# One-bank maxima on VectorE, and maxima moved to the query rows by DMA, in a two-layer gated cross-attention kernel

## The diff under test

Every maximum bank is reduced by an instruction of its own. GpSimd cuts the 4 joined maxima per query block in two parts (`high`, `low`) in columns of a 32-column tile; VectorE transposes that tile in 32x32 blocks, two groups after the maxima are joined, and four DMAs (one per block of 32 partitions, on the SyncE queue) write the two rows of the query tile. The turning matmuls on TensorE and the copy on ScalarE are gone, and the first score matmul of a step waits for the DMAs. 15 items (not 12) of step n+2 run during step n, and the one burst with four items is the third, not the ninth. In `load_heads` the four DMAs are issued ahead of the fourth group of keys.

```diff
@@ -69,13 +69,14 @@
 NPAIR = HALF // P
 NM = KCH * NPAIR
 MW = 494
-AHEAD = 12
+AHEAD = 15
 BURST = 3
 NB = NT // BURST
 VH = 2 * H
-FULL_BURST = 8
-ROWS_AT = 16
-MPARTS = 3
+FULL_BURST = 2
+ROWS_GROUP = 3
+TURN_AFTER = 2
+SQUARE = 32
 FREE_AT = (NM - AHEAD) // BURST
 K_GROUPS = [(0, 3), (3, 6), (6, 9), (9, KCH)]
 UPPER = 6
@@ -112,13 +113,11 @@
 def item_groups():
 
     out, i = [], 0
-    for k, burst in enumerate(BURSTS):
+    for burst in BURSTS:
         left = len(burst)
-        first = k >= len(FIRST_ITEMS) // 2
         while left:
-            two = left > 1 and not first and i % MB != MB - 1 and ITEMS[i][0] == ITEMS[i + 1][0]
-            out.append((i, 2 if two else 1))
-            i, left, first = i + out[-1][1], left - out[-1][1], False
+            out.append((i, 1))
+            i, left = i + 1, left - 1
     return out
 
 
@@ -128,13 +127,10 @@
 
 def score_bursts(n):
 
-    steps = [[("score", n, BURST * b + i) for i in range(BURST)] for b in range(NB)]
-    if n + 1 < VH:
-        steps[ROWS_AT - 1].append(("rows", n + 1, 0))
-    return steps
-
-
-SCORES = [("rows", 0, 0)] + [u for n in range(VH) for step in score_bursts(n) for u in step]
+    return [[("score", n, BURST * b + i) for i in range(BURST)] for b in range(NB)]
+
+
+SCORES = [u for n in range(VH) for step in score_bursts(n) for u in step]
 SCORE_AT = {u: n for n, u in enumerate(SCORES)}
 
 
@@ -208,9 +204,8 @@
         o_raw = sb("o_raw", [P, QGW])
         m_part = sb("m_part", [P, 2, NM])
         m_neg = sb("m_neg", [P, 2, NPAIR])
-        m_left = sb("m_left", [P, 2, NPAIR])
-        m_cut = sb("m_cut", [P, NPAIR, MPARTS], BF16)
-        ident_b = sb("ident_b", [P, P], BF16)
+        m_hl = sb("m_hl", [P, 2, SQUARE], F32R)
+        m_rows = sb("m_rows", [P, 2, SQUARE])
         w_att = sb("w_att", [P, 2, 4, C])
         b_col = sb("b_col", [P, 2, 2])
         b_row = sb("b_row", [P, 2, C])
@@ -256,7 +251,7 @@
         NCH = -(-TK // HALF)
         chunk_w = [min(HALF, TK - HALF * c) for c in range(NCH)]
         CTX_CHUNKS = [(0, 2 * HALF), (2 * HALF, 6 * HALF), (6 * HALF, TK)]
-        ROW_IN, SMALL_IN = 2 * 16, 16 * 11
+        ROW_IN, SMALL_IN, MAX_IN = 2 * 16, 16 * 11, (P // SQUARE) * 16
         K_IN, Q_IN, OUT_IN = 4 * 16, 4 * 16, (QG + 2) * 16
         Q_BANK = 0, 4
 
@@ -443,11 +438,23 @@
                 for what in range(QG + 2) if n < VH - 1 else range(3):
                     move_rows(sp, n, what)
 
+            def move_maxima(l, n):
+
+                sp.wait_ge(sem("m_turned"), l * VH + n + 1)
+                off = n % QRING * HALF
+                rows = q_ring[KR + 1:KR + 1 + PARTS, off:off + HALF].rearrange("a (p x) -> a p x", p=NPAIR)
+                for b in range(P // SQUARE):
+                    sp.dma_start(rows[:, :, SQUARE * b:SQUARE * b + SQUARE].bitcast(F32),
+                                 m_rows[SQUARE * b:SQUARE * b + PARTS * NPAIR, n % 2, :]).then_inc(sem("rows_in"), 16)
+
             def load_heads(l):
 
                 for n in range(VH - 1):
-                    if n % 2 and n // 2 + KRING < H:
-                        for g, (_, c1) in enumerate(K_GROUPS):
+                    keys_left = n % 2 and n // 2 + KRING < H
+                    for g, (_, c1) in enumerate(K_GROUPS):
+                        if g == ROWS_GROUP:
+                            move_maxima(l, n + 1)
+                        if keys_left:
                             sp.wait_ge(sem(f"scored{l}"), SCORE_AT["score", n, min(4 * c1, NT) - 1] + 1)
                             load_keys(l, n // 2 + KRING, g)
                     if n + QRING < VH:
@@ -461,6 +468,7 @@
             load_context()
             load_first0()
             setup()
+            move_maxima(0, 0)
             load_heads(0)
             sp.wait_ge(sem("bo_added"), 1)
             attention_rows(sp, 1)
@@ -473,6 +481,7 @@
             sp.dma_start(w1_1, a["w1_1"].rearrange("e d f -> d e f")).then_inc(sem("experts_in1"), 16)
             sp.dma_start(w2_1.rearrange("p e t d -> p (e t) d"),
                          a["w2_1"].rearrange("e (t f) d -> f (e t) d", f=P)).then_inc(sem("experts_in1"), 16)
+            move_maxima(1, 0)
             load_heads(1)
             move_out(1, VH - 1)
             for half in range(2):
@@ -542,8 +551,8 @@
                     link(nc.gpsimd.tensor_scalar(pick_h[32 * g:32 * g + H, :].rearrange("p (h d) -> p h d", d=HD), of, 1.0, 0.0, ALU.mult, ALU.add))
                 for e in range(E):
                     link(nc.gpsimd.memset(rank[:, e:e + 1], float(E - e)))
-                link(nc.gpsimd.tensor_tensor(pick_e[:, :], ident_f[0:2 * E, 0:E], ident_f[0:2 * E, E:2 * E], ALU.add))
-                nc.gpsimd.tensor_scalar(ident_b[:, :], ident_f[:, :], 1.0, 0.0, ALU.mult, ALU.add).then_inc(sem("constants"), 1)
+                link(nc.gpsimd.memset(m_hl[:, :, :].bitcast(F32), 0.0))
+                nc.gpsimd.tensor_tensor(pick_e[:, :], ident_f[0:2 * E, 0:E], ident_f[0:2 * E, E:2 * E], ALU.add).then_inc(sem("constants"), 1)
                 pool.wait_ge(sem("constants"), 1)
 
             def low_keys(c):
@@ -577,15 +586,12 @@
             def cut_maxima(l, n):
 
                 pool.wait_ge(sem("m_whole"), l * VH + n + 1)
-                if n:
-                    pool.wait_ge(sem(f"scored{l}"), SCORE_AT["rows", n - 1, 0] + 1)
-                of, left = m_neg[:, n % 2, :], m_left[:, :, :]
-                link(nc.gpsimd.tensor_scalar(m_cut[:, :, 0], of, 1.0, 0.0, ALU.mult, ALU.add))
-                link(nc.gpsimd.tensor_tensor(left[:, 0, :], of, m_cut[:, :, 0], ALU.subtract))
-                link(nc.gpsimd.tensor_scalar(m_cut[:, :, 1], left[:, 0, :], 1.0, 0.0, ALU.mult, ALU.add))
-                link(nc.gpsimd.tensor_tensor(left[:, 1, :], left[:, 0, :], m_cut[:, :, 1], ALU.subtract))
-                nc.gpsimd.tensor_scalar(m_cut[:, :, 2], left[:, 1, :], 1.0, 0.0, ALU.mult, ALU.add).then_inc(sem("m_parts"), 1)
-                pool.wait_ge(sem("m_parts"), l * VH + n + 1)
+                if l * VH + n > 1:
+                    pool.wait_ge(sem("m_turned"), l * VH + n - 1)
+                of, high, low = m_neg[:, n % 2, :], m_hl[:, n % 2, 0:NPAIR], m_hl[:, n % 2, NPAIR:2 * NPAIR]
+                link(nc.gpsimd.tensor_scalar(high, of, 1.0, 0.0, ALU.mult, ALU.add))
+                nc.gpsimd.tensor_tensor(low, of, high.bitcast(F32), ALU.subtract).then_inc(sem("m_low"), 1)
+                pool.wait_ge(sem("m_low"), l * VH + n + 1)
 
             def add_out_bias(l):
 
@@ -630,9 +636,6 @@
                     add_mask((n - 3) // 2)
                 if n == 3 + 2 * (NFULL // MCH):
                     fold_mask()
-            pool.wait_ge(sem("scored0"), SCORE_AT["score", VH - 1, NT - 1] + 1)
-            nc.gpsimd.memset(q_ring[KR:KR + 32, 0:2 * HALF].bitcast(F32), 0.0).then_inc(sem("row_cleared"), 1)
-            pool.wait_ge(sem("row_cleared"), 1)
             add_residual()
             add_out_bias(1)
             for n in range(VH):
@@ -700,14 +703,6 @@
                     act.wait_ge(sem("o_moved"), OUT_IN * (l * VH + n))
                 A(o_raw[:, :], ps[:, 7, 0:QGW], ACT.Identity).then_inc(sem(f"o_raw{l}"), 1)
 
-            def set_rows(l, unit):
-
-                _, n, _ = unit
-                off = n % QRING * HALF
-                act.wait_ge(sem(f"scored{l}"), SCORE_AT[unit] + 1)
-                A(q_ring[KR:ROWS_EXP, off:off + HALF], ps[KR:ROWS_EXP, e_bank(unit), :], ACT.Identity
-                  ).then_inc(sem(f"exp_done{l}"), 1)
-
             def exp_unit(l, unit):
 
                 _, n, t = unit
@@ -719,15 +714,11 @@
 
             def exp_all(l):
 
-                set_rows(l, ("rows", 0, 0))
                 act.wait_ge(sem(f"q_stored{l}"), 2 * 16)
                 for n in range(VH):
                     for b, step in enumerate(score_bursts(n)):
                         for unit in step:
-                            if unit[0] == "rows":
-                                set_rows(l, unit)
-                            else:
-                                exp_unit(l, unit)
+                            exp_unit(l, unit)
                         if n and b == 0:
                             evacuate(l, n - 1)
                 evacuate(l, VH - 1)
@@ -904,17 +895,28 @@
 
                 dve.wait_ge(sem(f"mx_done{l}"), GROUP_OF[ITEM_AT[n, NM - 1]] + 1)
                 if n > 1:
-                    dve.wait_ge(sem("m_parts"), l * VH + n - 1)
+                    dve.wait_ge(sem("m_low"), l * VH + n - 1)
                 V.tensor_reduce(m_neg[:, n % 2, :], m_part[:, n % 2, :].rearrange("p (c q) -> p q c", q=NPAIR), AX.X, ALU.max, negate=True
                                 ).then_inc(sem("m_whole"), 1)
 
+            def turn_maxima(l, n):
+
+                dve.wait_ge(sem("m_low"), l * VH + n + 1)
+                if l * VH + n > 1:
+                    dve.wait_ge(sem("rows_in"), MAX_IN * (l * VH + n - 1))
```

(27 more changed lines are left out.)

## The computation

```python
x = x + tanh(g_xattn[0]) * xattn0(layernorm(x), ctx)      # ctx: 6404 x 128
x = x + tanh(g_ffn[0])   * moe0(layernorm(x))             # 8 experts, top 2
x = x + tanh(g_xattn[1]) * xattn1(ctx, ctx, layernorm(x), mask)
x = x + tanh(g_ffn[1])   * moe1(layernorm(x))

def xattn(...):
    attn = einsum('bhtd,bhsd->bhts', qh, kh) * scale      # 16 heads x 1024 x 6404
    attn = softmax(attn, axis=-1)                          # exp(s - max over the 6404 keys)
    out  = einsum('bhts,bhsd->bhtd', attn, vh)
    return out.transpose(0, 2, 1, 3).reshape(b, t, c) @ Wo.T + bo
```

## Baseline

| what | value |
|---|---|
| time, median of 3 runs | 2469.12 us (2462.61 to 2488.66) |
| the profiled execution: time / span | 2462.14 us / 2460.3 us |
| mean granted TensorE clock | 0.975 of full speed |
| busy share of the span: TensorE, VectorE, ScalarE, GpSimd | 97%, 86%, 77%, 6% |
| chain of waits that ended last, by line | VectorE L900 41%, TensorE L1215 20%, TensorE L1225 17%, TensorE L1185 4% |
| in the stretch 1400 to 1900 us: TensorE, VectorE, ScalarE busy of 500 us | 498.42, 490.65, 437.56 |
| ScalarE, three exponentials in a row (L718) | 1.57 us |
| ScalarE, one copy of maxima (L708, x64) | 589 ns |
| from issue to landing: mask 640 KB / expert weights 2,048 KB | 8.2 us / 10.0 us |

### Its profile

The page is one execution under the profiler, slowest core; times in us unless marked ns, Lnnn a source line. Parts: engine busy times, 40 slices in busy tenths (PEclk is TensorE's granted clock), DMA queues, the critical chain, the costliest instruction groups (busy, mean ns, idle before and its releaser), DMA issues.

```text
span 2460.3 us, 80478 instructions
## 1 busy us (share of the span) xinstructions
PE 2386.2 (97%) x34129; PEld 1382.7 (56%) x34129; DVE 2117.0 (86%) x2861; ACT 1887.5 (77%) x3594; POOL 150.9 (6%) x409
## 2 busy tenths in 40 slices
PE   8899999999999999987988999999999999999989
PEld 3556566655565655544444655655555565555543
DVE  4799999999999999954347999999999999999354
ACT  4588888888888888854333888888888888888822
POOL 4200000000000000001000000000000000000000
PEclk9999999999999999998996999999999999999989
DMA  4311111111110000021001000000000000000000
GB/s 179 116 45 45 45 45 45 45 45 45 45 45 34 34 34 34 5 110 43 12 22 55 34 34 34 34 34 33 33 33 33 33 33 33 33 33 13 3 1 9
DMA packets 43042, 99.49 MB, mean 40 GB/s; under 512 B 7060, under 2 KB 19640, under 8 KB 42424
## 3 DMA queue, kind: packets, MB, share of 16 engines
q1 hardware_dynamic: 41192, 93.97, 10.6%
q10 hardware_dynamic: 1488, 0.34, 0.1%
HBM read 77.11 MB, written 15.74 MB: 38 GB/s over the span
## 4 chain that ended last, share of the span: by engine, by line
PE 54%; DVE 42%; DMA 1%; POOL 1%; issue 1%; ACT 0%; SPq 0%; ACTq 0%; DVEq 0%; POOLq 0%
DVE m_part L900 41%; PE ps L1215 20%; PE ps L1225 17%; PE ps L1348 4%; PE ps L1185 4%; PE ps L1356 4%; PE ps L1139 1%; PE ps L1106 1%; PE ps L1170 1%; PE ps L1368 1%; PE ps L1238 1%; DMA w_att<-in_wq 0%; DMA k_parts<-k_ring 0%; PE ps L1324 0%; PE ps L1148 0%
## 5 line engine op out<-in xcount | busy, mean ns | idle before, releaser
L900 DVE TENSOR_REDUCE m_part<-ps 128x1 f32<-128x494 f32 (+1 forms) x2464 | 1954.1, 846 | 92.7 <-PE ps L1215 69.5
L718 ACT ACTIVATE probs<-ps 128x512 f32<-128x512 f32 (+1 forms) x3264 | 1711.1, 597 | 274.4 <-PE ps L1185 253.2
L1185 PE MATMUL ps<-q_ring,k_ring 35*128 35x512 f32 x3264 | 1190.1, 453 | 0.5 <-ACT probs L718 0.4
L1215 PE MATMUL ps<-k_ring,q_ring 33*128 33x494 f32 x3328 | 1160.7, 447 | 18.6 <-DVE m_part L900 12.6
L1225 PE MATMUL ps<-probs,v_all 128*9 128x128 f32 x26112 | 919.0, 274 | 0.0
L1215 PEld LDWEIGHTS ps<-k_ring,q_ring 33*128 33x128 f32 x3328 | 522.0, 186 | 511.3 <-DVE m_part L900 288.9
L1225 PEld LDWEIGHTS ps<-probs,v_all 128*9 128x9 f32 x26112 | 605.2, 90 | 294.9 <-issue 248.5
L1185 PEld LDWEIGHTS ps<-q_ring,k_ring 35*128 35x128 f32 x3264 | 524.6, 184 | 40.4 <-ACT q_ring L708 22.8
L583 POOL TENSOR_SCALAR m_cut<-m_neg 128x4 bf16<-128x4 f32 x64 | 12.9, 202 | 1874.0 <-DVE m_neg L908 1873.9
L771 ACT ACTIVATE probs<-ps,b_col 128x512 f32<-128x512 f32 x32 | 20.3, 684 | 66.9 <-PE ps L1348 66.9
L1020 DVE TENSOR_TENSOR probs<-big,ps 128x512 f32<-128x512 f32 x40 | 25.0, 682 | 43.1 <-ACT probs L759 25.0
(11 more groups left out here) (147 smaller groups left out, 691.7 us busy)
## 6 DMA issues: line engine op xcount, KB each, us to landing
k_ring<-k_parts SPq DMA_DIRECT2D x372, 96.0 KB
k_ring<-k_parts SPq DMA_DIRECT2D x124, 112.2 KB
q_ring<-q_parts SPq DMA_DIRECT2D x240, 32.0 KB
big<-in_mask_t SPq DMA_DIRECT2D x10, 640.0 KB, 8.2
k_parts<-k_ring SPq DMA_DIRECT2D x12, 512.0 KB, 3.6
k_parts<-big SPq DMA_DIRECT2D x12, 512.0 KB, 3.2
o_t<-o_raw SPq DMA_DIRECT2D x254, 4.0 KB
big<-in_w SPq DMA_DIRECT2D x1, 2048.0 KB, 10.0
```

The costliest lines, as they stand in the source:

```text
L718: A(kept(n, t)[0:k, :], ps[0:k, e_bank(unit), :], ACT.Exp, scale=SCALE).then_inc(sem(f"exp_done{l}"), 1)
L900: V.tensor_reduce(m_part[:, n % 2, j:j + m], ps[:, i % MB:i % MB + m, 0:MW], AX.X, ALU.max).then_inc(sem(f"mx_done{l}"), 1)
L1185: pe.matmul(bank, k_ring[0:ROWS_EXP, koff:koff + P], q_ring[0:ROWS_EXP, qoff:qoff + HALF], start=not masked, stop=True).then_inc(sem(f"sco ...
L1215: pe.matmul(bank, q_ring[row:row + ROWS_MAX, qoff:qoff + P], k_ring[row:row + ROWS_MAX, koff:koff + MW], start=not masked, stop=True).then ...
```

## Measured

The kernel now needs 48.3% more time.

| | before | after |
|---|---|---|
| median | 2474.96 us (4 runs, 2462.61 to 2488.66) | 3669.26 us (4 runs, 3662.18 to 3680.11) |
| profiled execution, time / span | 2462.14 / 2460.3 us | 3662.18 / 3660.0 us |
| mean granted TensorE clock | 0.975 | 0.567 |

The ratio is 1.4827, with a 95% interval of 1.4733 to 1.4922: the changed kernel is 48% slower. Ratios in this text leave out an execution over 1.5% longer than the fastest of its kernel; there is one, of 3093.41 us, in experiment 1. The page of the profile after: the span and the busy times, three of the rows of 40 slices (busy in tenths, and the granted clock in tenths of full speed), the chain, and the groups of VectorE, ScalarE and TensorE in the steps (busy, mean ns | idle before, releaser).

The account below looks back on a forecast made before the run. VectorE was taken to bound the steps: 31.3 us falling to 30.8 to 30.9, 28 us over 62 steps, less the costs at the layer starts, net about 20 us less; predicted 2447 us, range 2424 to 2482.

Parts of the forecast that it names:

- the DMAs in steady steps should be hidden ... so 5 us remain for the landing: Steady steps: maxima whole some 9 us before need; VectorE's lag takes 2.3 us, two groups 1.2, leaving 5 us to land.
- The rival: Steps: DMAs land late behind key loads on the same queue, each step starts 1 us late, 2510 us; slower by over 1%: 0.14.
- single banks on VectorE: Steps: 52 single reductions at 0.582 us, joining and transpose make 30.6 us; 30.8 to 30.9 us expected, 0.45 less.
- the 1.6 that the prediction put down to starvation: Steps before: VectorE never starved would need 29.7 us but takes 31.3; about 1.6 us lost as pairs wait for two banks.
- The estimate of 28 us for 62 steps: Steps of both layers: 0.45 us less per step, over 62 steps 28 us saved.
- the starts: Layer starts: three more items each without overlap (2 x 1.8 us), pairs gone (2 x 1 us), first DMAs 3 to 6 us.
- the turning matmuls: Steps: four turning matmuls and the 0.36 us wait for the copy per step leave TensorE.

Follow-up runs that it names:

- experiment 1: Changed kernel with the four DMAs of maxima issued ahead of the third group of key loads, not the fourth: 2459.08 us, ratio 0.9918 to the kernel before.

## Afterwards

### Why the prediction was wrong

The forecast was 2447 us, 22 less than the 2469 measured before, with slower by over 1% at 0.14. The kernel took 3669 us, 48% more.

**The main cause.** TensorE's clock fell to half after a single stall in step 2 of each layer, and stayed there until the layer's last step. In that step the first score matmul waited 2.44 us (second layer: 2.25 us) for the DMAs with the maxima; the granted clock was 1.0 before (2.4 GHz) and 0.5 (1.2 GHz) from some 2 us after. A step then takes 50.95 us, against 30.49 us at full clock. 30 steps in each of two layers, 20.5 us more in each, are about 1,230 us; the span of the changed kernel is 1,213 us longer than that of the same kernel with the DMAs issued one key group earlier. The proof from both sides: the kernel before with nothing but one stall of 2.36 us put into step 2 of each layer took 3666.6 us (one run), and the changed kernel with its four DMAs issued before the third group of key loads, not after it, took 2459.08 us (ratio 0.9918, 0.9862 to 0.9975), in the traced run with the clock at 1.0 in the steps. (One of its four runs took 3093.41 us.)

**The step that failed: "the DMAs in steady steps should be hidden ... so 5 us remain for the landing".** It left 5 us for the landing (5.5 by its own terms) and called the DMAs hidden, without a figure for how long they take. The time left for them was in fact longer than it reckoned, 6.9 us from the first issue to the need. But issuing four DMAs took 2.6 us of them, which the sum left out, and in odd steps the third group of key loads was on the same queue just ahead, at about 50 GB/s for 384 KB. The matmul could start 9.35 us after the first issue. With the third group issued behind them instead, the same DMAs, issued at the same moment, were not waited for; their packets moved by 179.6 us, where they had moved at about 184.2.

**The rival was named with the wrong price.** The prediction's way to slower was exactly this, DMAs landing behind key loads, priced as 1 us per step, 62 us in all. It priced a stall by its own length. The stalls in the steps were 4.7 us together, and their effect on the clock some 1,200. The profile before had the hint. Its granted clock dips at the layers' starts, at 80 us after TensorE has run dry and again at 1290 us, and the kernel has dummy matmuls in the first bursts of step 0, called `keep_warm`; in its steps TensorE's waits for maximum banks were never longer than 0.5 us (1400 to 1900 us). The row of granted clock of the kernel before, and two of its windows:

```profile
PEclk9999999999999999998996999999999999999989
```

```profile
80.00:85.00 5.00, 0.00 (x0) 0.00 (x0) 1.10 (x2) 0.00 (x0) 4.51 (x7) 0.50 0.19 66
90.00:95.00 5.00, 5.00 (x48) 2.25 (x46) 4.02 (x5) 1.81 (x4) 0.00 (x0) 1.00 0.17 59
```

So an idle TensorE loses its clock in this kernel too, and the prediction had no term for the clock.

**Right in kind, too small in size: single banks on VectorE.** The forecast was 30.8 to 30.9 us a step for 31.3, by losing the pairs' shorter time per bank and gaining back the time in which VectorE starved. The full-clock steps took 30.5 us. Taking every bank alone in the kernel before, and nothing else, gave 2417.45 us, ratio 0.9782 (0.975 to 0.9813): VectorE's idle time ahead of a reduction went from 13.1 to 1.5 us in 750. That is about 0.5 us a step of the 1.6 that the prediction put down to starvation; where the rest lies was not looked into. The estimate of 28 us for 62 steps was too small: 0.76 us times 62 are 47 us.

**Missed, and covered by the rest: the starts and the turning matmuls.** The prediction expected 3 to 6 us for the first DMAs and something for taking the turning off TensorE. A step with rows by DMA is 0.06 us shorter than one with single banks alone, and no more. With the DMAs issued one key group earlier the first layer's rows were turned at 85 us, but the SyncE queue was issuing the setup's loads until 100 us, the 2 MB of expert weights near their end, and needed 12.4 us more to issue the four DMAs; TensorE waited 17.9 us for them. Against the kernel before, the second joining of maxima comes 26 us later in the first layer, and the second layer's start is another 9 us longer. So that kernel has 2447.3 us of span, which is the number that was forecast, by luck: a gain of 49 us over 60 steps and a loss of 35 us at the starts, where the prediction had 28 and some 9 to 12. (Those make 16 to 19 us and not about 20, and 20 less than 2469 is 2449; both slips are small.)

On the clock, the Trainium skill's page "TensorE: Matmul & The Clock Gate", in "HAM oscillation — how this bites in real kernels", tells of a kernel in which waits for DMAs between groups of matmuls put the engine back to half rate. The fall in this trace is of that kind, after a wait of 2.44 us, shorter than the waits told of there. The same page says in "What's actually happening" that "activity releases the throttle". In these steps it did not: 600 us from 2400 to 3000 us were recorded as 600 us busy at a granted clock of 0.50. The measurement decides: what the profile calls a busy TensorE did not bring the clock back here. It came back at the layers' starts, with dummy matmuls in the bursts. In the changed kernel with those dummies put into every even step too (3181.53 us, one run) it came back again and again, and was lost again at late DMAs.

What stays open: what it is in these steps that keeps the clock down once it has fallen, since no run varied their matmuls (in the changed kernel the clock rose in the last step of the first layer, after projections of 128 rows by 128 columns had joined the scores, and not in that of the second, which has none), and what a shorter stall would do, which was not tried. And the variant with the DMAs issued earlier is not safe: one of its four runs took 3093.41 us at a mean clock of 0.716, for a reason that no trace shows.

### What to carry to other kernels

Before a dependence of TensorE is moved to a DMA, ask what one late arrival does to the clock, not only how long it is: a stall of 2.4 us, once in a layer, cost 600 us, because these steps held a full clock but did not regain it. Take the time for landing from the whole queue, with what was issued just ahead at its real rate and the issue of the DMAs themselves (0.65 us each here). And when a kernel changes by tens of per cent, read the row of granted clock first, and the busy shares later.

### What the runs showed of the hardware

- A TensorE that is recorded as busy for all of 600 us can run at a granted clock of 0.50 the whole time; the same TensorE instructions held 1.00 for 940 us in a run (130 to 1070 us, DMAs issued one key group earlier) where the clock had come back in the layer's first step and TensorE did not stall after it. Without added matmuls each state lasted until the last step of its layer.
- With added matmuls in every even step the clock rose from 0.5 to 1.0 in the middle of a layer, in some of these steps (at about 300 and 490 us) and not in others (195.9 to 211.6 us). Once, after a stall of 2.39 us, it was back within 7 us.
- Key loads of 96 KB each, with a leading broadcast of two, moved at about 50 GB/s with 0.12 to 0.14 of the DMA engines' time, and four 1 KB DMAs issued behind them were usable 9.35 us after the first issue. Their small packets moved together at about 184.2 us, 8 us after the first issue; with less ahead of them the last moved by 179.6 us, 3.5 us after it.
- VectorE's reductions of one bank overlap their neighbours: 1,278 of 662 ns each took 744.7 us, 583 ns a piece; by the row of one single and one pair at the start (1.77 us, less 0.666 for the single) a two-bank reduction adds 1.104 us, 5% less per bank. Still the steps with pairs were longer, 31.31 us against 30.55. That a pair holds two of the four banks is the likely reason; no run with a longer ring tested it.
